# A four-layer graph network on eight cores: layouts made on the host, the values of layer 0 made first, and new instruction orders on every engine

## The chip, the cores and the metric

The kernel runs on the 8 cores of one Trainium2 chip. Every core runs the same program on its own 2 of the 16 batches; no core waits for another. The metric is the device time in microseconds (us) of the slowest core. Within a core, TensorE (PE, with its weight loads as PEld), VectorE (DVE), ScalarE (ACT), GpSimd (POOL) and SyncE (SP, which here only issues DMAs) run side by side and meet at semaphores.

## The reference, cut to what matters

x is (16, 512, 256), adj is (512, 512), 0 or 1. Four layers follow each other, each as `x = layernorm(x + layer(x))`:

```python
# layer 0
q, k, v = x @ Wq.T, x @ Wk.T, x @ Wv.T
rel = adj.T * (q @ k.T)
rel = rel / norm(rel, axis=2)
layer0 = rel @ v
# layer 1: graph convolution with the degree-normalized adj
layer1 = (dinv * adj * dinv) @ (x @ W1) + b1
# layer 2: three steps of a gated unit; a = adj @ h feeds the gates z, r and the candidate hv
h = (1 - z) * h + z * hv
# layer 3: attention of 8 heads, masked by adj
layer3 = softmax(q @ k.T / sqrt(32) + (adj - 1) * 1e9) @ v @ Wo + bo
```

## The kernel before, in words

**Precision.** Most products are done in three passes (`mm3`, lines 1093 to 1096): each fp32 operand is split into a high part in fp32r (a copy, made by ACT) and a low part (the difference, made by DVE or POOL), and high x high, low x high and high x low are summed in PSUM. So between two products stands a chain: PE writes PSUM, ACT copies the high part (`..._hi`), DVE subtracts for the low part (`..._lo`), PE goes on. Transposes are PE instructions against an identity, in plain fp32.

**Order.** There is no planner in the kernel: each of the blocks `sync`, `gpsimd`, `scalar`, `vector` and `tensor` is a hand-written list of calls, executed in that order, with a wait on a semaphore ahead of what it needs. The two batches of a core (b = 0, 1) are interleaved so that one has work on PE while the other is being split or normalized.

**Start.** SP issues all loads in a row (lines 265 to 281): Wk and Wq of layer 0, x transposed of batch 0, Wv, adj, x, then batch 1, then the weights of layers 2, 1, 3, ten small bias loads. `adj_n` is adj as rows, 1 MB. On PE, 14 transposes of the identity (L1385) come first, then `g0` = the product of Wq and Wk (L1390), the transpose of Wv (L1116), and `y_of(0)`.

**Layer 0.** Per batch: `y = g0 x` (L1163), `gram` = the 512x512 scores (24 passes of 512 columns), then DVE masks them with adj (`rel_of`), ACT and DVE split them (`rel_hi`, `rel_lo`), and PE makes `u_of` = x.T rel (24 passes of 512 columns); u is split again by ACT and DVE and `o_of` = u.T Wv (24 passes of 256 columns) gives the layer's output. The row norms go another way: ACT squares rel (`rel_squares`), POOL adds four tiles into one (`squares`, L336 and L338), PE sums over partitions (`squares`, L1202), DVE copies, POOL takes the power -1/2 (L342). x in natural layout is split by POOL for u (`split_x`, L326, L330).

**The first two norms.** `sums_and_means` (DVE, L786) adds the input and sums rows, ACT squares around the mean (L503), DVE adds eps, POOL takes the root (`rstd_of`, L347), DVE scales (`scaled_x1`, L809), ACT and DVE split (L510, L815), and `t_of` = adj x1 (L1124, 16 passes of 512 columns) begins layer 1. POOL meanwhile normalizes x1 itself (`plus_bias`, L368: four instructions with a mean and a root per partition) and adds the bias (L359).

**Setup on PE.** adj is transposed on PE (16 transposes, L1148), and so are the five gate weights of layer 2 (20 transposes, L1116). ACT copies and DVE subtracts each result, from PSUM.

**Layer 2** has three steps of gathers (`a_of`), gate products (`u3_of`, `w4_of`, `w5_of`, `wd_of`, `u5_of`) and back-transposes (`hn_of`, L1285). **Layer 3** goes in 32 groups g per core (8 heads x 2 pairs of query tiles x 2 batches). A group is two scores (`score`, L1337), two masked copies with their maximum (`masked`, DVE L915), two exponentials (ACT L568), a reciprocal (DVE L921), two scalings (POOL L402), eight transposes (`probs_T`, L1350), a copy of each half to SBUF (ACT L575, DVE L927), and one quarter of the product with the values of the four heads before (`values`, L1368). The order is a loop over g: scores run exactly five groups ahead (AHEAD), and `values` for four key tiles is cut in four pieces, one for each group:

```python
            for g in range(ALL):
                probs_T(g)
                if g + AHEAD < ALL:
                    score(g + AHEAD)
                ...
                if g >= 4:
                    values(g // 4 - 1, PIECES[g % 4] if g // 4 < LAST else LAST_PIECES[g % 4])
```

The heads of batch 1 (`x3T_of`, `qk_of`, `v_of`) are fed in at fixed groups. After the last group come the last output products and a norm on DVE and POOL.

## Time and profile before

| | |
|---|---|
| device time, three runs | 301.81, 302.38, 303.08 us, median 302.38 |
| profiled execution, the slowest core (core 1) | span 299.5 us from the first to the last instruction |
| the eight cores' spans in it | 297.3 to 299.5 us |
| mean granted TensorE clock of the cores | 0.967 to 0.979 of full speed |
| what stands between the median and that span | 302.38 - 299.5 = 2.9 us |
| instructions of core 1 | 4656, of which 1604 matmuls or transposes on PE |
| read from HBM | 7.61 MB |

The profile gives the profiled execution's own time as this span. The numbers of the sections below are all of core 1 and of that execution, in us from its first instruction. "Busy" of PE counts overlapping, pipelined matmuls, so the distance from one start to the next says more than the duration.

### The profile page before, as it was taken

What the parts mean: (1) busy time and instruction counts of PE and PEld (TensorE: products, weight loads), DVE (VectorE), ACT (ScalarE), POOL (GpSimd) and SP (SyncE); (2) the same over time, 40 slices, a digit from 0 to 9 for tenths busy, and PEclk for the clock granted to TensorE, in tenths of its full rate; (3) what the DMA queues carried; (4) which work ended last, traced back from release to release, by engine and by line L of the source; (5) the groups of instructions that cost most, each with busy time, mean ns of one, the idle gap of its engine ahead of it and who ended that gap; (6) DMA issues with size and microseconds to landing.
All of it is one profiled execution on the core that took longest, in us unless ns stands there. A gap on an engine that the chain in (4) does not pass through costs nothing.

```text
span 299.5 us, 4656 instructions; the slowest of 8 cores (297.3 to 299.5 us)
## 1 busy us (share of the span) xinstructions
PE 278.1 (93%) x1604; PEld 216.8 (72%) x1604; DVE 221.9 (74%) x515; ACT 160.5 (54%) x339; POOL 117.4 (39%) x140
## 2 busy tenths in 40 slices
PE   7697997989999999999999999998699999999990
PEld 6586785878788788887888878775676677666680
DVE  0479589986687719894365948968998977999665
ACT  1347644355437543372333613546798888999510
POOL 1075968951812018000000002005589553766341
PEclk9799997989999999999999999999699999999998
DMA  7997200000000000000000000069541830840013
GB/s 165 312 306 198 38 1 1 2 0 0 3 0 0 3 0 2 0 0 0 2 0 0 0 2 0 0 135 197 128 105 24 191 72 17 176 90 3 2 35 105
DMA packets 13863, 17.35 MB, mean 58 GB/s; under 512 B 3600, under 2 KB 8464, under 8 KB 13840
## 3 DMA queue, kind: packets, MB, share of 16 engines
q1 hardware_dynamic: 13840, 17.05, 23.2%
q8 instruction: 13, 0.21, 0.3%
q14 instruction: 10, 0.08, 0.1%
HBM read 7.61 MB, written 1.05 MB: 29 GB/s over the span
## 4 chain that ended last, share of the span: by engine, by line
PE 64%; DVE 14%; POOL 5%; SPq 4%; ACT 4%; DMA 4%; issue 3%; POOLq 0%; DVEq 0%; ACTq 0%
PE ps L1094 11%; PE ps L1096 11%; PE ps L1095 11%; PE ps L1350 10%; PE ps L1124 10%; PE ps L1368 5%; PE ps L1337 4%; DMA sc<-in_L_gnn_u_w 4%; SPq L276 2%; ACT fa L503 1%; POOL rstd L347 1%; DVE stats L873 1%; PE ps L1285 1%; DVE xn L820 1%; SPq L271 1%
## 5 line engine op out<-in xcount | busy, mean ns | idle before, releaser
L347 POOL TENSOR_TENSOR rstd<-veps,mhalf 128x2 f32<-128x2 f32 x16 | 11.7, 730 | 112.2 <-DVE veps L879 94.8
L402 POOL TENSOR_SCALAR sc<-sc,rsum 128x512 f32<-128x512 f32 x64 | 43.5, 694 | 25.0 <-DVE rsum L921 25.0
L568 ACT ACTIVATE sc<-sc,nmax 128x512 f32<-128x512 f32 x64 | 45.7, 719 | 2.3 <-DVE nmax L915 2.3
L915 DVE CUSTOM_DVE_ANT_0 sc<-ps,mask 128x512 f32<-128x512 f32 x64 | 41.6, 684 | 1.5 <-PE ps L1096 1.5
L1350 PEld LDWEIGHTS ps<-ident,sc 128*128 128x128 f32 x256 | 29.0, 145 | 14.8 <-issue 7.0
L1350 PE MATMUL ps<-ident,sc 128*128 128x128 f32 x256 | 36.8, 287 | 3.0 <-DVE fa L927 1.5
L1124 PE MATMUL ps<-adjT,ra 128*128 128x512 f32 x128 | 33.1, 414 | 2.3 <-DVE ra L815 2.3
L750 DVE TENSOR_TENSOR ra<-ps,ra 128x512 fp32r<-128x512 f32 x24 | 16.2, 688 | 23.0 <-ACT ra L466 22.9
L1124 PEld LDWEIGHTS ps<-adjT,ra 128*128 128x128 f32 x128 | 24.8, 198 | 8.9 <-issue 3.1
L466 ACT CAST ra<-ps 128x512 fp32r<-128x512 f32 x24 | 13.7, 592 | 27.3 <-PE ps L1124 22.8
L1094 PE MATMUL ps<-ra,W_u 128*128 128x512 f32 x48 | 19.4, 404 | 0.2 <-DVE ra L845 0.2
L1368 PE MATMUL ps<-fa,vf 128*32 128x256 f32 x192 | 19.2, 389 | 0.0
L927 DVE COPY fa<-ps 128x512 f32<-128x512 f32 x24 | 16.4, 683 | 3.7 <-PE ps L1350 3.1
L1096 PE MATMUL ps<-ra,W_w 128*128 128x512 f32 x48 | 19.1, 397 | 0.0
L1096 PE MATMUL ps<-ra,W_u 128*128 128x512 f32 x48 | 19.0, 396 | 0.0
L1094 PE MATMUL ps<-ra,W_w 128*128 128x512 f32 x48 | 19.0, 396 | 0.0
L1095 PE MATMUL ps<-ra,W_w 128*128 128x512 f32 x48 | 18.9, 395 | 0.0
L1095 PE MATMUL ps<-ra,W_u 128*128 128x512 f32 x48 | 18.9, 394 | 0.0
L532 ACT ACTIVATE fa<-ps,cols 128x512 f32<-128x512 f32 x12 | 8.3, 690 | 16.1 <-PE ps L1096 16.1
L575 ACT COPY fa<-ps 128x512 f32<-128x512 f32 x24 | 14.0, 585 | 4.8 <-PE ps L1350 4.4
L1094 PE MATMUL ps<-ra 128*128 128x512 f32 (+1 forms) x40 | 16.3, 415 | 0.0
L856 DVE SCALAR_TENSOR_TENSOR fa<-fa 128x512 f32<-128x512 f32 x12 | 10.7, 888 | 6.9 <-ACT fa L526 6.9
(201 smaller groups left out, 704.7 us busy)
## 6 DMA issues: line engine op xcount, KB each, us to landing
ra<-ra SPq DMA_DIRECT2D x32, 128.0 KB, 2.4
adjT<-ra SPq DMA_DIRECT2D x32, 128.0 KB, 2.4
sc<-in_L_gnn_w_w SPq DMA_DIRECT2D x3, 512.0 KB, 11.0
fa<-in_x_T SPq DMA_DIRECT2D x2, 512.0 KB, 9.7
adj_n<-in_adj SPq DMA_DIRECT2D x1, 1024.0 KB, 10.4
fa<-in_x SPq DMA_DIRECT2D x2, 512.0 KB, 12.4
out<-xn SPq DMA_DIRECT2D x3, 256.0 KB, 2.2
sc<-in_L_gnn_u_w SPq DMA_DIRECT2D x2, 256.0 KB, 11.2
```

What stands on the lines that cost most here:

```text
L347: pool.tensor_tensor(rstd[:, b, k, half(c)], veps[:, b, k, half(c)], mhalf[:, 0:2], ALU.pow).then_inc(ln_r[b], 1)
L402: pool.tensor_scalar(SC[:, s % RING], SC[:, s % RING], rsum[:, s:s + 1], 1.0, ALU.mult, ALU.mult).then_inc(nrm, 1)
L568: nc.scalar.activation(SC[:, s % RING], SC[:, s % RING], ACT.Exp, bias=nmax[:, s:s + 1], scale=-1.0, accum_out=esum[:, s:s + 1]).then_inc( ...
L750: TT(dst[:, L, d], ps[:, bank + d], f32(dst[:, H, d]), ALU.subtract).then_inc(tile_l[b], 1)
L915: nc.vector.tensor_tensor_reduce(out=SC[:, s % RING], in0=ps[:, scores_of(g) + u], in1=mask[:, 2 * pair + u], scale=-1.0, scalar=3.0e38, o ...
L927: nc.vector.tensor_copy(pT[g % SLOTS][:, half(1)], two(PT_BANK[1])).then_inc(pt_c[1], 1)
L1094: mm(dst, w_h, m_h, start=first, stop=False, skip_group_check=again)
L1095: mm(dst, w_l, m_h, start=False, stop=False, skip_group_check=again)
L1096: return mm(dst, w_h, m_l, start=False, stop=last, skip_group_check=again)
L1124: ins = mm(ps[:, bank + q, :], xs[:, p, s, q * P:(q + 1) * P], adjT[:, H, s], start=s == 0 and p == H, stop=s == NT - 1 and p == L)
L1350: ins = nc.tensor.transpose(two(PT_BANK[c])[:, a, u * P:(u + 1) * P], SC[:, (2 * g + u) % RING, kt * P:(kt + 1) * P], ident[:, :])
L1368: ins = mm(ps[e * HD:(e + 1) * HD, out_bank(m), hf * 2 * P:(hf + 1) * 2 * P], vf[:, b, kt, head * HD:(head + 1) * HD], pT[(4 * m + e) % SL ...
```

## The change

Nothing of what is computed changes, except that layer 0 takes its product in another order. Five things are done:

1. **Layouts on the host.** The host brings every input into the order of SBUF: partition first, then tiles. Transposed copies of adj (1 MB more to load), of Wv and of the five gate weights come from the host, so the 16 + 20 + 4 transposes on PE with their results in PSUM are gone; ACT and DVE split these from SBUF. Loads that belong together are one DMA (Wk with Wq, u3 with u5, q, k and v, the eight bias columns, the two bias rows); x transposed of batch 0 comes in two halves. SP waits in its queue before two loads: for g0 on PE before u3 and u5, and for adj's low part before q, k and v, as the staging space is shared.
2. **Values first.** Layer 0 makes v = x Wv (`values_0`) from the split transposed x, before the scores are masked, and then `o_of` = rel.T v: 4 x 4 tiles x 3 passes of 256 columns. `u_of`, its splits and the split of natural x on POOL are gone; v is split by ACT and DVE instead. Per batch that is 24 + 48 passes of 256 columns in place of 24 of 512 and 24 of 256.
3. **Warming.** 9 matmuls of the identity (two passes each) stand before g0 in place of 14 transposes, and 14 more between g0 and y. y is cut in a part that needs only the high part of x, and one that needs the low.
4. **Orders.** Every engine's list is written out call by call in halves and quarters. In the first two layers the norms go half by half through POOL: root, x1 of this half, then the root of the other half. The row sums of adj move from DVE to ACT. In layer 2 the order of steps 1 and 2 stays; in step 0 of batch 0 `u5_of` goes before `wd_of`.
5. **Attention.** Scores, masks and exponentials are placed one by one, at most about five groups ahead, in an irregular order; `values` comes as two key tiles at a time in every second group. A mask waits until the transposes have read the buffer it overwrites.

```diff
-    WARM_UP = 14
+    WARM_UP, WARM_ON = 9, 14
-    PIECES = ((0,), (1,), (2,), (3,))
+    PIECES = ((), (0, 1), (), (2, 3))
...
-            for dst, src in ((stk0, wk0), (stq0, wq0)):
-                sp.dma_start(dst, rows(src)).then_inc(w0_in, 16)
-            sp.dma_start(XT[0], xtv[0]).then_inc(xt_in[0], 16)
-            sp.dma_start(stv0, rows(wv0)).then_inc(wv0_in, 16)
-            sp.dma_start(adj_n[:, :, :], rows(adj)).then_inc(adj_in, 16)
-            sp.dma_start(XIN[0], xv[0]).then_inc(x_in[0], 16)
-            sp.dma_start(XT[1], xtv[1]).then_inc(xt_in[1], 16)
-            sp.dma_start(XIN[1], xv[1]).then_inc(x_in[1], 16)
...
+            sp.dma_start(st0, w0).then_inc(w0_in, 16)
+            for d in range(DT):
+                sp.dma_start(XT[0][:, d], x_t[0][:, d]).then_inc(xt_in[0], 16)
+            sp.dma_start(stv0, wv0).then_inc(wv0_in, 16)
+            sp.dma_start(adj_n[:, :, :], adj).then_inc(adj_in, 16)
+            sp.dma_start(XT[1], x_t[1]).then_inc(xt_in[1], 16)
+            sp.dma_start(XIN[0], x[0]).then_inc(x_in[0], 16)
+            for dst, src in ((st4, w4), (st3, w3), (st5, w5)):
+                sp.dma_start(dst, src).then_inc(w2_in, 16)
+            sp.dma_start(mask[:, :, :], adj_t).then_inc(adjT_in, 16)
+            sp.wait_ge(g0_ps, 1)
...
+            sp.dma_start(stus, us).then_inc(us_in, 16)
+            sp.dma_start(st1, w1).then_inc(b_in, 16)
+            sp.dma_start(XIN[1], x[1]).then_inc(x_in[1], 16)
...
+            sp.dma_start(sto, wo).then_inc(w3_in, 16)
+            sp.wait_ge(adjT_l, 2)
...
+            sp.dma_start(mask[:, 0:3, :].rearrange("p k (a d) -> p (k a) d", a=DT), qkv).then_inc(w3_in, 16)
...
+            def x1_norm(b, c):
+                gp.wait_ge(ln_r[b], root_at(0, c))
+                gp.wait_ge(x1s_f[b], c + 1)
+                settle(gp)
+                for s in (2 * c, 2 * c + 1):
+                    ins = pool.tensor_scalar(xg[b][:, s], xg[b][:, s], mv[:, b, 0, s, 0:1], rstd[:, b, 0, s:s + 1],
+                                             ALU.subtract, ALU.mult)
+                ins.then_inc(x1_r[b], 1)
...
+            constants()
+            degree_roots()
+            squares(0, 0)
+            squares(0, 1)
+            w4_sum()
+            all_squares(0)
+            w3_sum()
             row_norms(0)
...
+            w3_less_w4()
+            rstd_of(0, 0, 0)
+            x1_norm(0, 0)
+            rstd_of(0, 0, 1)
+            x1_norm(0, 1)
+            w5_sum()
+            w1_low()
+            plus_bias(0, 0)
+            squares(1, 0)
+            squares(1, 1)
+            plus_bias(0, 1)
+            all_squares(1)
...
+            def masked(s):
...
+                if s >= RING:
+                    dve.wait_ge(pt_ps, 2 * ((s - RING) // 2) + 2)
...
+            flag_copy()
             rel_of(1, 0)
+            gate_weights("w4")
+            x1s_lo(0, 0)
+            scaled_x1(0, 1)
             rel_of(1, 1)
+            x1s_lo(0, 1)
+            rel_lo(1, 0)
+            rel_lo(1, 1)
+            values_lo(1, 0)
+            values_lo(1, 1)
...
-            def u_of(b, tiles):
-                pe.wait_ge(xs_l[b], 1)
-                for s in tiles:
-                    if s % 2 == 0:
-                        pe.wait_ge(rel_l[b], s // 2 + 1)
-                    for q in range(DT):
-                        c = slice(q * P, (q + 1) * P)
-                        ins = mm3(ps[:, 4 * b + q, :], XNS[b][:, H, s, c], XNS[b][:, L, s, c], RELH[b][:, s], RELL[b][:, s],
-                                  s == 0, s == NT - 1)
...
+            def busy(times):
+                for _ in range(times):
+                    mm(ps[:, CROW_BANK, 0:P], ident[:, :], ident[:, :], start=True, stop=True)
...
+            def values_0(b, c):
+                pe.wait_ge(xT_l[b], 2)
+                pe.wait_ge(setup_l, 2)
+                if b == 1:
+                    pe.wait_ge(rel_f[1], 1)
+                natural_tiles(two(VALUE_BANK[b] + c), HTS[b], W["wv0"], c).then_inc(va_ps[b], 1)
...
+            def o_of(b, s):
+                if s == 0:
+                    pe.wait_ge(va_l[b], 2)
+                if s % 2 == 0:
+                    pe.wait_ge(rel_l[b], s // 2 + 1)
+                for t in range(NT):
+                    c = slice(t * P, (t + 1) * P)
+                    ins = mm3(natural(4 * b + 2)[:, t], RELH[b][:, s, c], RELL[b][:, s, c], XNS[b][:, H, s], XNS[b][:, L, s],
+                              s == 0 and t % 2 == 0, s == NT - 1, True)
...
+            busy(9)
+            g0()
+            busy(14)
+            y_high(0, 0)
+            y_high(0, 1)
+            values_0(0, 0)
+            y_low(0, 0)
+            y_low(0, 1)
+            values_0(0, 1)
+            gram(0, 0)
+            gram(0, 1)
+            gram(0, 2)
+            gram(0, 3)
+            y_high(1, 0)
+            y_high(1, 1)
+            y_low(1, 0)
+            y_low(1, 1)
+            o_of(0, 0)
+            o_of(0, 1)
+            o_of(0, 2)
+            o_of(0, 3)
+            squares(0)
             gram(1, 0)
...
+            flag()
+            lo_words = flag_value()
+            values_0(1, 0)
+            values_0(1, 1)
             t_of(0)
...
+            o_of(1, 0)
+            o1_of(0, 0)
+            o_of(1, 1)
+            o1_of(0, 1)
             squares(1)
...
+            hn_of(1, 2, 0)
+            hn_of(1, 2, 1)
             score(0)
+            score(1)
+            score(2)
+            qk_of(0, 3)
             v_of(0, 0)
             score(3)
             score(4)
...
+            score(5)
+            score(6)
+            score(7)
+            v_of(0, 1)
+            probs_T(0, 0)
+            probs_T(0, 1)
+            probs_T(1, 0)
+            score(8)
```

## Rows read from the trace of the kernel before

**Rows 1.** The page: busy time, share of the span and instructions of each engine

```profile
PE 278.1 (93%) x1604; PEld 216.8 (72%) x1604; DVE 221.9 (74%) x515; ACT 160.5 (54%) x339; POOL 117.4 (39%) x140
```

**Rows 2.** Windows by stage: length, each engine's busy time, PE clock, DMA share, GB/s

```profile
0.00:11.20 11.20, 7.01 (x27) 5.83 (x27) 1.83 (x2) 2.93 (x4) 0.76 (x8) 0.94 0.80 201
...
21.50:47.50 26.00, 21.66 (x123) 17.76 (x122) 20.57 (x43) 14.70 (x30) 17.96 (x16) 1.00 0.33 82
47.50:69.40 21.90, 20.89 (x109) 18.43 (x109) 20.50 (x48) 9.76 (x19) 16.04 (x14) 0.84 0.00 1
...
102.20:190.20 88.00, 87.79 (x401) 70.68 (x399) 57.88 (x95) 34.81 (x57) 9.51 (x7) 1.00 0.00 1
...
205.60:220.00 14.40, 10.84 (x54) 8.75 (x54) 13.12 (x43) 10.77 (x28) 8.76 (x13) 0.76 0.69 149
220.00:292.20 72.20, 71.70 (x622) 48.94 (x619) 61.10 (x178) 57.01 (x141) 44.08 (x64) 1.00 0.31 69
```

**Rows 3.** Waits of PE: for whom, us in total, times, longest

```profile
PE ps L1116 <- DMA sc<-in_L_gnn_Wv: 2.5, 1, 2.5
PE ps L1124 <- DVE ra L815: 2.3, 2, 2.1
PE ps L1116 <- POOL sc L390: 1.6, 1, 1.6
```

**Rows 4.** Windows: two of the stretches at the low clock (columns as rows 2)

```profile
10.00:13.40 3.40, 3.27 (x9) 2.47 (x10) 1.72 (x3) 0.59 (x1) 0.00 (x0) 0.51 1.01 371
47.50:50.90 3.40, 3.40 (x8) 2.75 (x9) 3.35 (x4) 1.73 (x3) 3.40 (x4) 0.50 0.00 0
```

**Rows 5.** Timeline of PE: start, duration, line, tiles, shape, count

```profile
4.63 2.83 PE L1390 MATMUL ps<-sc,xn 128*128 128x256 f32 x8
...
11.18 0.77 PE L1094 MATMUL ps<-ra,W_g 128*128 128x512 f32 x1
...
28.41 0.39 PE L1095 MATMUL ps<-ra 128*128 128x512 f32 x1
28.64 0.39 PE L1096 MATMUL ps<-ra 128*128 128x512 f32 x1
...
102.07 1.03 PE L1285 MATMUL ps<-ident,fa 128*128 128x128 f32 x8
```

**Rows 6.** The chain that ended last, in order of time: start, duration, what

```profile
34.02 1.29 POOL fa L338
...
38.34 0.91 DVE xn L786 x4
...
44.03 0.71 POOL rstd L347
...
47.50 5.54 PE ps L1124 x16
...
277.10 0.57 PE ps L1368 x8
...
278.10 0.12 PE ps L1096
...
279.27 0.87 PE ps L1350 x8
280.14 1.00 PE ps L1368 x16
```

**Rows 7.** Weight loads of the 256-column passes of layer 1, by line and form

```profile
L1094 PEld LDWEIGHTS ps<-W_w,ra 128*128 128x128 f32 x16 | 3.0, 188 | 0.1
```

**Rows 8.** Timeline of POOL: x1 normalized, batch 0 and batch 1

```profile
46.97 7.05 POOL L368 TENSOR_SCALAR xn<-xn,mv,rstd 128x256 f32<-128x256 f32 x4 [1.00 <-DVE fa L809]
...
75.79 5.11 POOL L368 TENSOR_SCALAR xn<-xn,mv,rstd 128x256 f32<-128x256 f32 x4 [1.17 <-DVE fa L809]
```

**Rows 9.** Timeline of DVE in the attention: first mask, fifth copy of probabilities

```profile
198.24 0.69 DVE L915 CUSTOM_DVE_ANT_0 sc<-ps,mask 128x512 f32<-128x512 f32 x1 [0.44 <-PE ps L1096]
...
221.80 0.67 DVE L927 COPY fa<-ps 128x512 f32<-128x512 f32 x1
```

More of the change, by code:

```diff
@@ new lines, in _ @@
+            score(17)
+            probs_T(4, 0)
+            x3T_of(1, 1)
+            probs_T(4, 1)
+            score(18)
+            score(19)
+            score(20)
+            score(21)
+            probs_T(5, 0)
+            probs_T(5, 1)
+            qk_of(1, 0)
+            score(22)
+            score(23)
+            values(0, 0)
+            values(0, 1)
+            probs_T(6, 0)
+            probs_T(6, 1)
+            qk_of(1, 1)
+            score(24)
+            probs_T(7, 0)
@@ L1512, with rows, batches @@
     nc = bacc.Bacc("TRN2", target_bir_lowering=False, num_devices=CORES, dynamic_dma_scratch_size=2048)
-    x = np.asarray(inputs["x"])
+    given = {name: np.asarray(a) for name, a in inputs.items()}
+    x, adj = given["x"], given["adj"]
     mine = x.shape[0] // CORES
-    split = {"x": x, "x_T": x.transpose(0, 2, 1)}
+    def rows(*arrays):
+        return np.concatenate([a.reshape(-1, P, a.shape[-1]).transpose(1, 0, 2) for a in arrays], axis=1)
+    def batches(a):
+        return a.reshape(a.shape[0], -1, P, a.shape[-1]).transpose(0, 2, 1, 3)
@@ L1516 @@
+    split = {"x": batches(x), "x_T": batches(x.transpose(0, 2, 1))}
     cores, args = [{} for _ in range(CORES)], []
-    for name in _INS:
+    for name in ["x", "x_T", "adj", "adj_T", "w0", "wv0_T", "w1", "w3_T", "w4_T", "w5_T", "us_T", "qkv", "wo",
+                 "bias_cols", "bias_rows"]:
         for c in range(CORES):
-            a = split[name][c * mine:(c + 1) * mine] if name in split else np.asarray(inputs[name])
+            a = split[name][c * mine:(c + 1) * mine] if name in split else shared[name]
@@ new lines @@
+    return out.transpose(0, 2, 1, 3).reshape(x.shape)
```

2130 lines of the change are left out of this document (1302 added, 828 removed).

## The prediction

> **What bounds the kernel now.** I read the page first, then the windows by stage, PE's waits, PE's timeline, the chain of waits, and the POOL and DVE timelines. PE is busy 93% of the span, DVE 74% [rows 1], so the question is where PE is not at full pace. The windows tell [rows 2]. In steps 1 and 2 of layer 2 (102 to 190) PE lacks 0.2 us in 88: the change, which leaves that order alone, can win nothing there. From 220 to 292 PE lacks 0.5 us in 72, so only less PE work helps. The loose stretches are 21.5 to 47.5 (4.3 us idle), 47.5 to 69.4 (1.0 us idle, clock 0.84) and the front of the attention, 205.6 to 220 (3.6 us idle, clock 0.76). PE's waits name the causes: Wv's landing 2.5 us, the split of x1 2.3, the gate sums on POOL 1.6 [rows 3]. After such idling the trace grants the low level, 1.2 of 2.4 GHz, for 3.4 us at a time: at 10.0 after the wait for Wv, at 47.5 after the wait for x1 [rows 4]. PE is busy all through the second, so it costs 3.4/2 = 1.7 us.
>
> **Part 1, the first two layers.** I count from the first pass of y(0) at 11.18 to hn_of of batch 0 at 102.07 [rows 5]: 90.9 us. Steady pitches: 0.23 us for 512 columns (28.41 to 28.64) [rows 5], 0.12 for 256, 0.87/8 = 0.11 for a transpose [rows 6]. Work before: 192 passes of 512 in products and 64 in four gathers, 256 x 0.23 = 58.9; 96 of 256, 11.5; 52 transposes, 5.7; two groups of row sums and the constant row, each put at about the price of a group of eight transposes, 2.9 with the flag; together 79.0. So 11.9 us are idle or slow.
>
> Removed: 16 + 20 transposes, 4.0 us (the 4 of Wv lie before the count). Exchanged: 48 passes of 512 (11.0 us) for 96 of 256 (11.5), +0.5. Columns are the same, weight loads double. That no load shows is read from the other passes of 256 columns, which load new weights each time (0.19 us a load in layer 1 [rows 7]) and still follow each other at 0.12 (the output product at 278.10 [rows 6]). New work 75.5 us, 3.5 less.
>
> Start: y needs g0's two parts and the high part of x; its low part is no longer ahead of it (a DVE pass of 1.2 us goes). But 14 matmuls of two passes stand in PE's queue behind g0. No row has them; nearest is the transpose, also 128 columns in fp32, so 28 x 0.11 = 3.0 us at full clock, 6.0 at half. g0 ran from 4.63 to 7.46 [rows 5] and should end near 7.5 again, so y starts at 10.5, or 13.5 if the clock is still low. I take 10.5, since PE no longer idles there: 0.7 earlier, and the slow stretch at 10.0 is left out.
>
> Then the new list, walked with the durations of the chain [rows 6]: about 1 us a DVE or ACT step on two tiles, 1.3 a POOL sum, 0.7 a root. y(0) 12 x 0.23 and v(0) 24 x 0.12 bring PE to 16.2, gram(0) 24 x 0.23 to 21.7, as before. y(1) fills the masking to 24.5, o_of(0) takes 48 x 0.12 to 30.2. The last split of rel ends at 25.5, the first square at the same time, then four sums on POOL at 1.3 each: 30.6, so the row sums wait 0.5. gram(1) ends at 37.1. The DVE list has flag_copy (behind PE's flag at 37.2) ahead of rel_of(1, 0), 1.2 us, and values_0(1) waits for the latter: 39.0, 1.6 idle, done at 41.9. Beside it runs the norm: row sums copied 31.7, root of the norms 32.9, mean 34.3, squares 35.4, root 36.3, scaled half 0 37.3. **POOL becomes a link:** root of half 0, then x1_norm of half 0, then root of half 1. Two such instructions took 7.05/2 = 3.5 us in batch 0 and 5.11/2 = 2.6 in batch 1 [rows 8]; before, they ran behind both roots and delayed nobody. I take 3.0: 40.3, the second root 41.0, scaled 41.9, a mask of batch 1 on DVE 43.1, and half 1 of x1 is split at 43.7, where PE could use it at 42.8: 1.0 idle. t_of(0) ends at 46.6 (before 47.5 + 5.5 = 53.0 [rows 6]). Behind it: 0.8 waiting for the split of v(1), queued behind rel_lo on DVE; 1.2 for POOL's squares(1), queued behind w5, w1 and the bias; 2.8 around the first transposes of h, whose norm is queued behind mean_0(1) on DVE. With 0.6 of small waits the idle time is 8.5, in place of 11.9. hn_of then starts at 10.5 + 75.5 + 8.5 = 94.5: **7.6 us earlier**, of which 0.7 is the start, 3.5 work, 3.4 waits.
>
> The Trainium skill ("GPSIMD Engine Reference", Key points) says that POOL shares its SBUF interfaces with DVE and contends with DVE instructions with two inputs; by the rule the slow price holds wherever DVE is busy. Held to the dear price on both batches, it would make the sum 0.5 us smaller for each of the two roots. The trace agrees so far as the dearer four ran in the stretch where DVE is busy 20.5 of 21.9 us [rows 2].
>
> Moved at no cost: splits of adj and gate weights read SBUF, same sizes; row sums go to ACT, hidden by gram(0) (24 x 0.23 = 5.5 us, in which ACT's list has only a split of v and of x(1)); without that cover 4 x 0.6 = 2.4 us would stand ahead of the splits of rel. POOL loses x's splits. The loads: 8.2 MB in place of 7.3. adj's transpose ends the first 5.75 MB; with 2.0 MB by 11.2 and then 371 or 201 GB/s [rows 2, 4] it lands at 21 to 30, and its split is due at 42, before t_of(0). SP's wait for g0 (7.5) holds u3, u5, W1 and x(1), none needed before 30; its wait for adj's low part (31) holds q, k, v, needed from 95 on. Both cost nothing; past 38 every us of adj.T would cost t_of one. The mask's new wait is for transposes five groups back, done before the scores it masks are issued: nothing, and 0.1 a mask on DVE if not.
>
> **Part 2, front of the attention.** DVE rules it: 13.1 of 14.4 us busy [rows 2]. Its first mask starts at 198.24 and its fifth copy of probabilities at 221.80 [rows 9]. In the new list score 0 stands ahead of the last key product (6 x 0.23 = 1.4 us), so the first mask can start 1.4 earlier, at 196.8. The stretch of 23.6 us holds 18 masks at 0.69, 5 copies at 0.67 and, by hand, 5 us of norms and splits: 20.7, so about 2.9 of waits could go too, 4.3 in all. PE still idles there and may still fall to the low clock. I take **3.0**, nearer the upper end since more scores stand ready ahead of the masks; the ends are 0 and 4.3.
>
> **Part 3, pieces of values.** One key tile costs 0.57 (8 passes), two in a row 1.00 instead of 1.14 [rows 6]: 0.14 saved. m = 0 to 5 are cut in four before and in two pairs after: 12 x 0.14 = 1.7; m = 6 loses one pair, 0.14. **1.5**, all on PE, the bound from 220 on. DVE is busy 61 of 72 us there, so it has room for 1.5. The tail after PE's end stays; outputs leave in rows twice as long, 0 to 0.3, taken as 0.
>
> **Sum.** 7.6 + 3.0 + 1.5 = 12.1. The profiled span 299.5 becomes 287.4; with the 2.9 between span and median, 290.3.
>
> **The rivals.**
> A. *Loose first layers.* The stalls I count let the clock fall again, as 2.1 us of waiting did at 47.5 [rows 3, 4]; two stretches at 1.7 us and small change. For: every stall above is of 1 to 2.8 us. Against: before, half of them passed at full clock. Gain 3.8 instead of 7.6: 294.1. With 13.5 as the start it would be 297. Chance 0.17.
> B. *The attention gives nothing.* DVE's list is as full as before and a mask placed early delays a copy. Only part 1 and the pieces count: 302.4 - 9.1 = 293.3. Chance 0.12.
> C. *Nearly no stalls in the first layers.* POOL's pair costs 2.4, queues fit: 4.5 of the 8.5 us idle go: 285.8. For: PE has other work at each point. Chance 0.14.
> D. *Slower.* The irregular attention order: PE, DVE, ACT and POOL each keep a fixed list, and where one list has a score or mask a place too early, PE waits for a buffer. Before, such waits came to 3.6 us at the front and 0.5 from 220 on [rows 2]. From 0.45 us in each of 27 groups (12.1 us) it eats the whole gain; at 0.6 it gives 306.5. Against: from 220 on DVE has 11 us of slack in 72, ACT 15. Chance 0.05.
> E. *Weight loads show.* If 48 extra loads of 0.19 us [rows 7] stood open, 9 us: 299.3. The pitch of 0.12 [rows 6] speaks against. Chance 0.02. By the Trainium skill ("TensorE: Matmul & The Clock Gate", The mechanism, and LDWEIGHTS for the price) a weight load overlaps running matmuls only where row groups differ, which here is nowhere; at that page's 128/1.2 = 107 ns a load the estimate is 5.1 us more, 295.4. The trace disagrees.
> F. *It doesn't do what it says.* Loads land no sooner and adj.T lands late enough that t_of starts at 47.5 as before: about no change, 302. Chance 0.02.
>
> **How the numbers follow.** The forecast, 290.3, has 0.48. A measurement of this kernel can tell 0.5% (1.5 us) from no change. The range runs from 283.5 (C, with 4.3 in part 2 and a quicker tail) to 297.0 (A and B together, 4 to 5 us kept). Faster by over 0.5%: forecast, A, B, C, E, less 0.01 of their edges, 0.92; within 0.5%: F and those edges, 0.03; slower: D, 0.05.
>
> **What would show it.** Right: 3.5 us less PE work; y(0) at 10 to 11 with the clock at 1.0; t_of(0) starting near 42 and broken in two; hn_of(0) near 94.5; the first mask near 189 and the fifth copy near 211; two-tile values at 1.00; PE full from there. Wrong: y(0) after 12, PE waits on DVE or POOL above 10 us in the first 90, or waits that recur in every group of the attention.

## The result, and the profile after

The changed kernel takes 304.6 us (302.65 to 305.5, four runs), 1.0069 of the kernel before, 95% interval 1.0038 to 1.0101. Once more on another chip, in the run e8 below, it took 1.0061 (1.0035 to 1.0088). It is slower by 0.6 to 0.7%, where 290.3 us, 4% faster, was forecast; 304.6 lies outside the range of 283.5 to 297.0. In some executions of e4 to e7 and e9 to e11, and in one of the kernel before, two to six cores were granted a mean clock of only 0.80 to 0.89; such executions are left out of the times below, and e11, which has no other, is read by its cores that were not held so.

The page of the profiled execution (302.65 us, span 300.9) has these lines, beside [rows 1]. It is the fastest of the four: the slowest cores of the other three span 302.2 to 303.4, and no trace of them was kept, so the lines explain why nothing was won, but not all of the 0.7%.

```profile
span 300.9 us, 4800 instructions; the slowest of 8 cores (296.8 to 300.9 us)
PE 275.6 (92%) x1644; PEld 221.3 (74%) x1644; DVE 219.5 (73%) x512; ACT 162.8 (54%) x347; POOL 113.1 (38%) x137
PE 69%; DVE 10%; POOL 8%; SPq 4%; issue 4%; DMA 3%; ACT 1%; POOLq 0%; DVEq 0%
```

PE has 2.5 us less busy time and the span is longer. The same line of the kernel before is

```profile
PE 64%; DVE 14%; POOL 5%; SPq 4%; ACT 4%; DMA 4%; issue 3%; POOLq 0%; DVEq 0%; ACTq 0%
```

By engine SP's queue and the DMAs have about the same share of the chain that ended last. By line they have not: before, it was the loads (SPq L276 2%, the landing of a gate weight 4%); now it is the stack transfers of the attention, which copy q and k of one head after the other within SBUF (SPq L295 4%, `DMA adjT<-ra` 3%). The windows by stage show where PE is not at full pace (columns: length, busy time of PE, PEld, DVE, ACT, POOL, PE clock, DMA share, GB/s):

```profile
11.20:37.90 26.70, 26.51 (x155) 22.95 (x154) 19.87 (x29) 16.17 (x30) 11.00 (x8) 1.00 0.69 226
37.90:70.00 32.10, 24.17 (x140) 20.53 (x139) 27.88 (x74) 17.58 (x39) 23.39 (x19) 0.89 0.03 11
70.00:100.80 30.80, 30.80 (x148) 25.45 (x149) 21.35 (x49) 16.11 (x35) 11.72 (x12) 1.00 0.00 1
100.80:194.00 93.20, 92.99 (x427) 75.13 (x425) 64.01 (x105) 37.64 (x62) 10.72 (x10) 1.00 0.00 1
194.00:225.00 31.00, 25.39 (x150) 19.29 (x148) 25.89 (x79) 22.25 (x56) 15.02 (x22) 0.89 0.64 136
225.00:293.50 68.50, 66.12 (x586) 48.81 (x578) 54.87 (x161) 49.63 (x125) 38.95 (x56) 0.98 0.30 67
```

Two stretches have most of the loss. From y(0) at 11.27 up to 37.9 the kernel is as good as forecast: full clock, 0.2 us idle in 26.7. Then PE idles 7.9 us in 32, at a mean clock of 0.89, and hn_of of batch 0 starts at 100.8 (before 102.07 [rows 5]; the middle core has 100.8 in both kernels). The second is the front of the attention, 5.6 us idle in 31 at 0.89. Another 2.4 us are idle from 225 on.

**From 30 to 61 us.** The timelines of DVE, POOL and PE (start, duration, engine, line, tiles, shape, count, idle time before and its releaser):

```profile
30.11 4.56 DVE L933 TENSOR_TENSOR adjT<-mask,adjT 128x1024 fp32r<-128x1024 f32 x2
34.60 0.15 DVE L1011 COPY ssq<-ps 128x4 f32<-128x4 f32 x1
...
40.27 1.20 DVE L1002 TENSOR_TENSOR fa<-ps,adj_n 128x1024 f32<-128x1024 f32 x1
...
44.50 0.16 DVE L1038 TENSOR_TENSOR rsd<-rstd,dinv 128x2 f32<-128x2 f32 x1 [1.82 <-POOL rstd L344]
```

```profile
30.07 1.29 POOL L336 TENSOR_TENSOR fa<-fa 128x512 f32<-128x512 f32 x1
31.32 2.27 POOL L374 TENSOR_TENSOR sc<-sc 128x512 f32<-128x512 f32 x1
...
40.43 3.34 POOL L352 TENSOR_SCALAR xn<-xn,mv,rstd 128x256 f32<-128x256 f32 x2 [1.18 <-DVE fa L1040]
43.74 0.72 POOL L344 TENSOR_TENSOR rstd<-veps,mhalf 128x2 f32<-128x2 f32 x1
45.63 4.89 POOL L352 TENSOR_SCALAR xn<-xn,mv,rstd 128x256 f32<-128x256 f32 x2 [1.17 <-DVE fa L1040]
...
52.35 1.71 POOL L386 TENSOR_TENSOR W_w<-vf,W_w 128x512 fp32r<-128x512 f32 x1
```

```profile
38.65 0.19 PE L1609 MATMUL ps<-ones,inexact 128*1 128x1 f32 x2 [0.59 <-DVE inexact L937]
41.62 0.55 PE L1496 MATMUL ps<-W_wv,ra 128*128 128x256 f32 x1 [2.78 <-DVE fa L1002]
...
45.95 1.09 PE L1519 MATMUL ps<-adjT,ra 128*128 128x512 f32 x4
...
54.12 0.39 PE L1496 MATMUL ps<-W_w,ra 128*128 128x256 f32 x1 [1.74 <-POOL W_w L386]
...
61.12 1.02 PE L1604 MATMUL ps<-ones,fa 128*128 128x1 f32 x8 [0.94 <-POOL fa L336]
```

DVE takes 4.56 us to split adj.T, and only then copies the row sums, which PE had made by 32.5. The norm of batch 0 starts 2.9 us later than I had walked it. Rel_of(1, 0) (L1002), which lets values_0(1) start, stands behind it and behind the flag, and PE waits 2.78 us; at 44.50 DVE waits for a root that POOL could not take up while it ran x1_norm; at 54.12 PE waits for the low part of W1, which stood behind both x1_norms.

**From 208 to 224 us**, the chain in order of time (start, duration, what; the lines left out are eleven more SPq L295 of 0.60 and small pieces):

```profile
206.65 2.42 PE ps L1755 x12
209.07 0.48 PE ps L1743 x2
209.62 0.60 SPq L295
210.27 0.60 SPq L295
...
218.23 0.60 SPq L295
218.87 0.60 SPq L295
219.51 4.04 DMA adjT<-ra
223.60 0.73 PE ps L1743 x2
```

Scores from 8 on read q and k from four stacks, one for each of four heads, and the stacks are filled twice per batch, each by four transfers. Score 9 has read the first stack at 209.6; only then may SP issue the transfers of the second filling, 16 of them, issued from 209.62 to 219.51 (0.66 us from one to the next), and the last takes 4.04 us to land. Score 22 waits for it at 223.60, 14 us after score 9. No order of DVE or PE alone shortens this much: with the landing of 2.4 us that such transfers mostly take it would be 12.4. And score 9 stood behind 12 transposes of the first probabilities. The same chain comes again before score 54 (it ends at 266.44 in this trace). By waits (us in total, times, longest), `PE ps L1743 <- DMA adjT<-ra: 4.5, 4, 1.8` heads PE's list, where [rows 3] had Wv.

### The profile page after: what moved, and what is told of

Read it like the earlier page. It is cut to its first block, busy times and chain, and to the rows that moved or that the text cites. A ratio compares the mean times of both kernels' runs of the same rounds, so it can differ in the third digit from the quotient of the medians.

```text
span 300.9 us, 4800 instructions; the slowest of 8 cores (296.8 to 300.9 us)
## 1 busy us (share of the span) xinstructions
PE 275.6 (92%) x1644; PEld 221.3 (74%) x1644; DVE 219.5 (73%) x512; ACT 162.8 (54%) x347; POOL 113.1 (38%) x137
## 4 chain that ended last, share of the span: by engine, by line
PE 69%; DVE 10%; POOL 8%; SPq 4%; issue 4%; DMA 3%; ACT 1%; POOLq 0%; DVEq 0%
PE ps L1496 13%; PE ps L1498 13%; PE ps L1497 12%; PE ps L1519 8%; PE ps L1755 8%; SPq L295 4%; PE ps L1772 4%; PE ps L1743 4%; DMA adjT<-ra 3%; POOL xn L352 3%; PE ps L1541 2%; PE ps L1692 1%; DVE xn L1015 1%; POOL fa L332 1%; DVE stats L1090 1%
## 5 line engine op out<-in xcount | busy, mean ns | idle before, releaser
L344 POOL TENSOR_TENSOR rstd<-veps,mhalf 128x2 f32<-128x2 f32 x16 | 11.8, 738 | 94.1 <-DVE veps L1096 84.6
L1755 PEld LDWEIGHTS ps<-ident,sc 128*128 128x128 f32 x256 | 30.8, 147 | 8.1 <-issue 3.1
L1519 PE MATMUL ps<-adjT,ra 128*128 128x512 f32 x128 | 31.9, 400 | 0.6 <-DVE ra L1059 0.4
L1519 PEld LDWEIGHTS ps<-adjT,ra 128*128 128x128 f32 x128 | 23.7, 188 | 7.3 <-DVE ra L1059 0.9
L987 DVE TENSOR_TENSOR ra<-ps,ra 128x512 fp32r<-128x512 f32 x20 | 13.5, 688 | 20.3 <-ACT ra L555 20.1
L555 ACT CAST ra<-ps 128x512 fp32r<-128x512 f32 x20 | 11.4, 585 | 23.5 <-PE ps L1519 23.3
L1496 PE MATMUL ps<-ra 128*128 128x256 f32 (+2 forms) x56 | 19.1, 359 | 2.0 <-DVE nmax L1131 1.8
L1497 PE MATMUL ps<-ra 128*128 128x256 f32 (+2 forms) x56 | 18.2, 342 | 0.0
L1498 PE MATMUL ps<-ra 128*128 128x256 f32 (+2 forms) x56 | 18.1, 340 | 0.0
L1772 PE MATMUL ps<-fa,vf 128*32 128x256 f32 x192 | 17.0, 385 | 0.0
## 6 DMA issues: line engine op xcount, KB each, us to landing
adj_n<-in_adj SPq DMA_DIRECT2D x1, 1024.0 KB, 10.1
```

Of the source, the lines that this page charges most:

```text
L987: TT(dst[:, L, d], ps[:, bank + d], f32(dst[:, H, d]), ALU.subtract).then_inc(tile_l[b], 1)
L1496: mm(dst, w_h, m_h, start=first, stop=False, skip_group_check=again)
L1497: mm(dst, w_l, m_h, start=False, stop=False, skip_group_check=again)
L1498: return mm(dst, w_h, m_l, start=False, stop=last, skip_group_check=again)
L1519: ins = mm(ps[:, bank + q, :], xs[:, p, s, q * P:(q + 1) * P], adjT[:, H, s], start=s == 0 and p == H, stop=s == NT - 1 and p == L)
L1755: ins = nc.tensor.transpose(two(PT_BANK[c])[:, a, u * P:(u + 1) * P], SC[:, (2 * g + u) % RING, kt * P:(kt + 1) * P], ident[:, :])
```

## The experiments

Measured by each kernel's trace on all eight cores, as the middle core (all cores): the start of hn_of of batch 0, the time from the last hn_of to PE's end, and the span. The ratio is to the kernel before on the same chip.

```
kernel                    ratio (95%)              hn_of start         hn_of end to PE's end   span
before                    1                        100.8 (100.2-102.3)  94.6 (94.3-95.0)       298.8 (297.3-299.5)
changed                   1.0069 (1.0038-1.0101)   100.8 (100.4-102.9)  97.0 (95.2-99.3)       299.0 (296.8-300.9)
e8 changed, again         1.0061 (1.0035-1.0088)   102.4 (100.5-103.0)  96.9 (94.6-98.6)       300.2 (297.6-301.2)
e1 old attention order    1.0020 (1.0006-1.0033)   101.1 (99.9-102.8)   94.3 (93.9-94.7)       298.5 (296.8-299.8)
e2 scores 8, 9 early      0.9981 (0.9969-0.9992)   102.2 (100.8-103.5)  95.0 (93.6-95.5)       297.7 (296.5-299.9)
e3 flag late              1.0148 (1.0114-1.0181)   102.9 (100.9-104.6)  96.6 (95.3-97.7)       300.9 (297.1-302.7)
e4 roots first            1.0006 (0.9975-1.0037)   100.7 (99.8-101.5)   95.9 (95.2-98.3)       298.4 (296.1-299.0)
e5 adj.T apart            1.0005 (0.9978-1.0032)   100.7 (98.6-101.0)   96.2 (94.1-96.9)       297.5 (295.4-298.4)
e6 lists rewritten        297.9, 298.7 us           98.0 (96.8-98.5)    95.8 (95.4-98.0)       294.9 (293.9-296.7)
e7 = e6 + e2              0.9786 (0.9756-0.9815)    97.6 (97.3-98.7)    93.9 (93.1-95.0)       292.5 (292.2-293.5)
e9 = e6 + old order       297.6 us                  97.7 (96.7-99.7)    93.1 (93.0-93.7)       293.6 (292.7-295.8)
e10 = e7 + masks          294.3, 294.6 us           97.2 (96.8-98.6)    93.3 (92.9-93.9)       291.9 (291.3-292.5)
e12 = e10 + fill + x1     0.9654 (0.9628-0.9681)    94.1 (93.4-94.8)    93.2 (93.0-93.9)       288.3 (287.8-289.0)
```

The changed kernel itself starts hn_of at 100.8 on one chip and 102.4 on another, so a step of one us in that column alone says little. The ratio is over all executions of a run, the other columns are from the trace of one; where fewer than three count, their times stand in place of a ratio. In e1 and e9 the last key product of batch 0, 1.4 us, stands ahead of the last hn_of, in the others of this change behind it: their third column has to be read 1.4 higher.

**e1.** On the four engines, from the last part of layer 2 on, the order of the loops of the kernel before, with the values in single pieces.

> The changed kernel with its first two layers and layer 2 as they are, and with the attention of the kernel before on all four engines: score, mask, exponential and copies in one fixed pattern per group, five groups ahead, one piece of values a group. Theory (the new attention order is what gives the gain back, by waits for the stacked q and k): the waits of the score matmuls for DMA go (4.5 us in four waits in the changed kernel), PE ends 94.6 us after the last transposes of h, as before, so at about 290 in place of 291.4 on the middle core, and the time is 301.5 to 303.5. Rival (the new order is no worse than the old one, the first layers alone disappoint): 304.6 or more, as what the pairs of value pieces save is lost too.

302.0 us, 1.002 of before, 0.4 to 0.5% under the changed kernel: 1.2 to 1.5 us, in the range of the theory. On its slowest core no score waits for a stack; those 4.5 us of waits are gone. With the 1.4 added, hn_of's end to PE's end is 95.7 against 96.9. So the new order costs 1.2 us net, and with what its pairs of values save (1.0, below) some 2 us gross.

**e2.**

```diff
 score(7)
+score(8)
+score(9)
 v_of(0, 1)
```
and on DVE masked(8) and masked(9) ahead of prob_copy(0).

> The changed kernel with four calls moved: scores 8 and 9 on PE directly behind score 7, ahead of the second half of V and of the first transposes of probabilities; their masks on DVE ahead of the first copy of probabilities. Theory (SP's queue is the bound of the front: 16 stack transfers of 0.64 us each that may only start once score 9 has read the old stack, then 2.4 to 4 us to land, then score 22): score 9 at 204 in place of 209.1, the last stack lands at 218.5 in place of 223.6, score 22 no longer waits, and the time falls by 2 to 3 us to 301.5 to 302.6. Rival (DVE is the bound of the front, its masks and copies fill it): scores 8 and 9 come earlier, but score 22 is held by DVE in place of the transfers, 304 to 305.

301.0 us, 0.8% under the changed kernel: the size expected, by another way. The ratio, 0.9981 (0.9969 to 0.9992), is the first below 1. Score 9 starts at 205.5 (middle core; 208.9 in the changed kernel) and not at 204, and the last stack does not land at 218.5. The chain of its slowest core:

```profile
212.39 0.48 PE ps L1743 x2
212.94 0.61 SPq L295
...
219.53 0.60 SPq L295
220.18 4.37 DMA adjT<-ra
224.59 0.50 PE ps L1743
```

The first stack's four transfers are now done early, and the other twelve hang on score 11, which still stands behind transposes. Against e8, group 6 of the transposes comes 1.6 us earlier, and another 1.0 is won where the same chain comes again. The rival, DVE as the bound of the front, fails: score 22 still waits for a transfer, and the time fell. SP's queue as the bound is shown; my date for it overlooked that each stack waits for its own score.

**e3.**

```diff
 mean_0(0, 1)
+rel_of(1, 0)
 squared_sums(0, 0, 0)
...
 values_0(1, 1)
+flag()
+lo_words = flag_value()
 t_of(0)
```
The first two lines and `squared_sums` are DVE's, the rest PE's, where flag and flag_value stood ahead of the values before; on DVE the split of W4 changes places with flag_copy.

> The changed kernel with the flag of the low words taken off the way: the first masking of batch 1 stands on DVE directly behind the means of batch 0, the flag's matmul and its reading stand on PE behind the values of batch 1. Theory (the flag's chain ahead of the masking holds values of batch 1 back): those values start at 39.3 to 39.8 in place of 41.6, at full clock, and end at 42.5 in place of 45.95. But what t_of needs next is the second half of x1, which hangs on POOL (the second root behind x1_norm), so that PE now waits 1 to 3 us there: hn_of of batch 0 starts 0 to 1.5 us earlier than 100.8 and the time is 303 to 304.6. Rival (the flag was the bound of this stretch): hn_of at 97.5, time 301.3.

305.9 us, 0.8% slower than the changed kernel, outside the theory's 303 to 304.6 and against the rival. hn_of of batch 0 starts at 102.9 and not 0 to 1.5 us before 100.8. Of the theory the start of the values (39.77) and the wait of 1 to 3 us behind them hold; that the move would cost nothing does not. PE on the slowest core:

```profile
39.77 0.36 PE L1496 MATMUL ps<-W_wv,ra 128*128 128x256 f32 x1 [1.49 <-DVE fa L1002]
...
43.90 1.17 PE L1519 MATMUL ps<-adjT,ra 128*128 128x512 f32 x4 [0.93 <-DVE ra L1045]
48.30 2.07 PE L1519 MATMUL ps<-adjT,ra 128*128 128x512 f32 x4 [3.23 <-DVE ra L1045]
```

The masking takes 1.2 us on DVE between the means and the variance sum, so x1 comes later still, and t_of now waits 3.23 us in its middle for the second half of it: the norm of x1 is the bound of this stretch, and what stands ahead of it is paid in full.

**e4.** On POOL, and for batch 1 rstd_of(0, 1, 1) likewise:

```diff
 rstd_of(0, 0, 0)
+rstd_of(0, 0, 1)
+w1_low()
 x1_norm(0, 0)
-rstd_of(0, 0, 1)
 x1_norm(0, 1)
```

> The changed kernel with POOL's list alone changed: both roots of a batch ahead of x1_norm, and the low part of W1 ahead of it too. Theory (POOL's x1_norm as a link costs by itself only what stands behind it: the 1.74 us wait for W1 and the low clock after it): second half of x1 split at 44.5 in place of 47.2, hardly used as PE is not there before 45.9; W1's wait of 1.74 goes, and with it perhaps 1.7 of low clock: hn_of at 97.5 to 99, time 301.5 to 303. Rival (POOL's total is the bound, so a later x1_norm holds back the squares of batch 1 and mean_1): hn_of within 0.5 of 100.8, time 304 to 305.

301.7 us, 0.5 to 0.6% under the changed kernel, with intervals that just touch. W1's wait is gone, and on the slowest core a wait of 3.0 us, up to 58.62, has come for the squares of batch 1: POOL ran x1_norm until 50.2 and the squares until 58.5. hn_of starts at 100.7, as the rival said and not at 97.5 to 99, so the first layers won nothing. The time is the theory's and not the rival's 304 to 305; where behind hn_of it was won (95.9 in place of 96.9 in the third column) this run does not show.

**e5.**

```diff
 adjacency_low(0)
+squares_copy(0)
 adjacency_low(1)
-squares_copy(0)
```
and on POOL w3_sum() behind row_norms(0).

> The changed kernel with two calls moved: POOL's sum of the halves of W3 (1.3 us) stands behind the root of the row norms, so that POOL is free while DVE splits the second half of adj.T; and DVE copies the row sums between the two halves of that split. Theory (while POOL and DVE both want SBUF for two inputs they take turns, instruction by instruction: each half of the split, 1.1 us of work, took 2.3 because a POOL sum of 1.3 ran inside it): the second half takes 1.2 in place of 2.31, the row sums are copied at 32.5 in place of 34.6, the means end at 36.3 in place of 38.1, the second half of x1 is split 1.5 to 2 us earlier, values of batch 1 start at 40 in place of 41.6, hn_of of batch 0 at 99 to 100 in place of 100.8 and the time is 0.5 to 2 us shorter than the changed kernel's. Rival (a split with both inputs in SBUF takes 2.3 us by itself, whatever POOL does): both halves stay at 2.3, the means move by the swap alone, 1 us or less, and the time does not change.

301.7 us, 0.6% under the changed kernel: 1.5 us under e8 on the same chip, as expected, and hn_of at 100.7 in place of 102.4. Two dates of the theory were missed, as the means ended at 37.0 and not 36.3, and hn_of did not come at 99 to 100. DVE and POOL on core 4:

```profile
29.70 2.34 DVE L933 TENSOR_TENSOR adjT<-mask,adjT 128x1024 fp32r<-128x1024 f32 x1
32.10 0.16 DVE L1011 COPY ssq<-ps 128x4 f32<-128x4 f32 x1
32.18 1.21 DVE L933 TENSOR_TENSOR adjT<-mask,adjT 128x1024 fp32r<-128x1024 f32 x1
34.31 0.48 DVE L1015 SCALAR_TENSOR_TENSOR xn<-ps,rnorm,fa 128x256 f32<-128x256 f32 x1 [0.92 <-POOL rnorm L340]
```

```profile
29.67 1.29 POOL L336 TENSOR_TENSOR fa<-fa 128x512 f32<-128x512 f32 x1
32.35 1.93 POOL L340 TENSOR_TENSOR rnorm<-ssq,mhalf 128x4 f32<-128x4 f32 x1 [1.39 <-DVE ssq L1011]
```

The half beside a POOL sum takes 2.34, the half beside none 1.21, and on the other seven cores it is 2.33 to 2.34 and 1.21 to 1.22: the theory holds and the rival (2.3 us by itself) falls. Even the root of four numbers, 1.02 us in the changed kernel, takes 1.93 when it starts inside the split. The Trainium skill ("SBUF — State Buffer", Who interferes with whom) describes the port pair that DVE and GpSimd share as a lock held for a whole instruction, for which the other engine waits. The trace agrees: the split beside the sum takes about the sum's rest plus its own 1.2 (1.26 + 1.21 = 2.47, measured 2.34), and the root about the split's rest plus its own 1.0 (1.04 + 1.02 = 2.06, measured 1.93).

**e6.** DVE's new list between the adjacency and the values of batch 1; POOL and ACT as the expectation says; the wait for the splits of W5 and U5 moved from u3_of to w5_of.

```diff
 adjacency_low(0)
+squares_copy(0)
 adjacency_low(1)
-squares_copy(0)
 mean_0(0, 0)
 mean_0(0, 1)
+low_flag()
 squared_sums(0, 0, 0)
-low_flag()
-scaled_x1(0, 0)
+rel_of(1, 0)
 squared_sums(0, 0, 1)
 flag_copy()
-rel_of(1, 0)
-gate_weights("w4")
-x1s_lo(0, 0)
+scaled_x1(0, 0)
 scaled_x1(0, 1)
-rel_of(1, 1)
+x1s_lo(0, 0)
 x1s_lo(0, 1)
+rel_of(1, 1)
```

> The changed kernel with the lists of POOL, ACT and DVE between 30 and 70 us written again by the waits seen in its trace: the split of adj.T apart from POOL's sums; the first masking of batch 1 between the two variance sums of batch 0; the flag's matmul ahead of the values of batch 1 and its reading behind them; both roots, then the low part of W1, then x1_norm on POOL; nothing on DVE between the second root and x1; squares of batch 1 ahead of the second bias; the sums and splits of W5 and U5 after all that. Theory (what gave the first layers' gain back is the order of these three lists, not a resource): PE waits from 32 to 75 of 3 to 5 us in place of 10, full clock through most of it, hn_of of batch 0 at 95 to 96.5, time 299 to 300.5. Rival (POOL's total, 16 us of roots, norms, sums and splits between 38 and 54, is the bound in any order): hn_of at 98.5 to 100, time 301.5 to 303.5.

297.9 and 298.7 us, better than its theory in the time, while hn_of, at 98.0, is 2 us later than it: 3 to 4 us under the pair 100.8 and 102.4 and not the 5 expected. The run moves some twenty calls at once: it shows what the order of these lists cost, not which call it was. What is left between y(0) and hn_of is 8.5 us of waits and 3.1 of low clock (middle core).

**e7.** The edits of e6 and e2 together.

> The kernel of the run before with scores 8 and 9 moved ahead as well, which took 2.6 us off the changed kernel. Theory (the two faults are independent, as more than 100 us lie between them): the gains add, 296.5 to 298. Rival (what the front gains depends on the clock that the waits ahead of it leave): less than their sum, 298.5 to 300.5.

295.5 us, better than either case. e6 alone is 4.9 us under e8 and e2 alone some 2.5 under the changed kernel; together it is 7.7, so the two faults are independent. The spread of the spans over the cores falls from 4.8 us (mean of e8's executions) to 1.7.

**e8.**

> The changed kernel itself once more, on the chip of the three runs above, so that they are compared with it there: 1.005 to 1.009 of the kernel before.

303.2 us, 1.0061: as expected.

**e9.** e6 with the loops of e1, but PIECES in pairs.

> The rewritten lists of the first layers (as two runs before) with the attention of the kernel before on all engines, but with the values made in pairs of key tiles. Theory (the new attention order is worth something only once scores 8 and 9 are early; a fixed pattern never makes score matmuls wait long for the stacks): from the last transposes of h to PE's end 93.3 us (94.3 with single pieces, less 13 pairs at 0.08), PE's end 1 later than in the kernel with scores 8 and 9 ahead, time 296 to 297.5. Rival (the fixed pattern is as good or better): 294.5 to 295.7.

297.6 us, one execution; hn_of's end to PE's end is 93.1, where the theory had 93.3. PE's end is at 286.0, 1.0 after e7's 285.0, as the theory said, though e7 ran on another chip; by the third column, with the 1.4 added, it is 0.6. So once its stack chain starts early, the new order looks worth 0.6 to 1 us over a fixed pattern; before that it cost 1 to 2.

**e10.** On PE, and masked(3) behind masked(2) on DVE:

```diff
 score(2)
+score(3)
 qk_of(0, 3)
...
 score(40)
+score(41)
 v_of(1, 1)
```

> The kernel of the rewritten lists with scores 8 and 9 ahead, and three more calls moved: score 3 on PE behind score 2 and its mask on DVE behind mask 2, so that score 7 (which needs the bank of mask 3) no longer waits 2.1 us; score 41 on PE behind score 40, which starts the 16 stack transfers ahead of score 54 about 3.5 us earlier. Theory (both waits are made by the place of one call each): PE's two waits of 2.1 us at 197 and 1.9 at 258 go, 293 to 294.5 in place of 295.7. Rival (DVE is full at the front, so its next mask or copy is late instead; and at 258 the transfers are held by scores 43 to 47 in turn): 295 to 296.

294.3 and 294.6 us, in the theory's range. PE waits for no stack any more, so the 1.9 us before score 54 are gone; the 2.1 us at 197 are still 1.7, now at score 8 and again for a mask on DVE, so the rival has half of this run.

**e11.**

```diff
-busy(14)
+busy(9)
```

> The kernel of the run before with 9 instead of 14 matmuls between g0 and the first product y. In the changed kernel these 14 end at 11.27 while DVE has g0's low part ready at 10.34, so they hold y back by 0.9. Theory: y at 10.3 to 10.5, everything behind it 0.5 to 0.9 earlier, time 0.5 to 0.9 below the run before. Rival (the first products then meet the low clock, which doubles their time): y at 10.4, but gram of batch 0 ends no earlier, time within 0.3 of the run before or above it.

On the middle core y(0) starts at 10.1, in e10 at 10.4, at full clock: 0.3 earlier, not 0.5 to 0.9. The cores read span 291.3 on the mean of all executions, in e10 291.8: 0.5 to 0.6 us, the lower end of the theory.

**e12.** On DVE, and t_hi(0, 0) and t_hi(0, 1) ahead of rel_squares(1, 0) on ACT:

```diff
 values_lo(1, 1)
+t_lo(0, 0)
+t_lo(0, 1)
 rel_lo(1, 1)
-t_lo(0, 0)
-t_lo(0, 1)
...
-gate_weights("u3")
 bias_rows()
-bias_columns()
...
 squares_copy(1)
+gate_weights("u3")
...
 x2_lo(0, 1)
+bias_columns()
```

> The kernel of the run before with seven calls moved for the two largest waits left in the first layers: ACT and DVE split t of batch 0 directly behind t_of, ahead of batch 1's squares and of the split of its last masked tiles (PE waited 2.0 us at 47.3 for it); DVE takes the split of U3 and the bias columns out of the way of the second norm of batch 0 (PE waited 2.1 to 3.7 us at 58 to 60 for it). Theory (these too are queue positions): the first wait goes; of the second, 1 to 2 us go; hn_of of batch 0 at 93.5 to 95 in place of 96.4 on the cores at full clock, their spans 288 to 290 in place of 290.7 to 292, time 291 to 293. Rival (POOL's squares and second bias, done at 56, now set the norm and the row sums): hn_of within 1 of 96.4, spans 290 to 292.

291.2 us (290.75 to 293.2, six runs), 0.9654 of the kernel before: the fastest kernel of this study, with every instruction of the changed kernel but five fill matmuls. Its slowest core:

```profile
37.90:70.00 32.10, 27.62 (x162) 23.53 (x163) 30.11 (x78) 19.19 (x42) 23.38 (x21) 0.95 0.01 2
190.00:225.00 35.00, 31.45 (x203) 24.29 (x201) 31.36 (x97) 27.55 (x69) 18.32 (x27) 0.95 0.64 137
225.00:281.50 56.50, 55.45 (x514) 40.24 (x513) 47.76 (x141) 43.81 (x112) 35.89 (x52) 1.00 0.31 69
```

4.5 us idle from 37.9 to 70 in place of 7.9, with DVE busy 30.1 of 32.1: little room is left there. hn_of, at 94.1, is in the range of the theory. Between y(0) and hn_of this core has 6.9 us of waits and 1.6 of low clock.

## Why the prediction was wrong

**Start: off by 0.8.** y(0) came at 11.27, not 10.5. The 9 warming matmuls ahead of g0 (18 passes, 0.22 us each, twice the pitch of the later ones) held PE until 5.59, where g0 had started at 4.63, so it ended at 8.4, not 7.5; and the 14 fill matmuls (28 passes at 0.11) ran from 8.2 to 11.3 while g0's low part was ready at 10.3. e11, with 9 in place of 14, starts y 0.3 earlier.

**Less PE work: right.** By their steady pitches, the passes from y(0) to hn_of of batch 0 come to some 75.4 us, where 75.5 was forecast; the 256-column passes of the values follow each other at 0.12. With that rival E falls: no weight load stood open here. The rule of "TensorE: Matmul & The Clock Gate" (The mechanism) of the Trainium skill, as I had applied it, asked for 5.1 us more; the trace disagrees with that, at 0.12 us a pass.

**Less waiting in the first layers: wrong, and the larger fault.** From y(0) to hn_of are 89.5 us; less the 75.4 this leaves 14.1, in place of the 8.5 that I summed and of the 11.9 before. Measured as the distance from one pass to the next less its steady pitch, on the slowest core (us):

```
what PE waited for                   forecast   measured
row sums of batch 0                  0.5        0.35
values of batch 1 (flag, masking)    1.6        3.6
second half of x1                    1.0        0.3
split of v of batch 1                0.8        0.4
low part of W1                       0          1.9
squares of batch 1                   1.2        1.1
first transposes of h                2.8        2.0
small waits                          0.6        1.5
sum of waits                         8.5        11.2    (before: 7.7)
passes at the low clock              0          3.0     (before: 4.2)
```

So waits grew by 3.5 us against the kernel before, as much as the work shrank. The steps that failed:
- "Moved at no cost: splits of adj and gate weights read SBUF, same sizes." The split of adj.T moved from PSUM to SBUF. Before, it came in four passes of 512 columns, 2.6 us in all, and POOL's sum beside it cost it nothing:

```profile
25.34 1.28 DVE L697 TENSOR_TENSOR adjT<-ps,adjT 128x512 fp32r<-128x512 f32 x2
...
25.65 1.26 POOL L390 TENSOR_TENSOR sc<-sc 128x512 f32<-128x512 f32 x1 [4.21 <-DMA sc<-in_L_gnn_u_w]
```

  Now it takes 4.56 beside POOL's sums. My walk also had it due only at 42, while DVE's list has it ahead of the copy of the row sums, which therefore came at 34.6 in place of my 31.7. Everything on x1 hangs on that copy. e5 starts the means 1.6 us sooner.
- POOL's two x1_norm at 3.0: 3.34 and 4.89 were measured. I had the dear price in [rows 8] and the rule beside it, and took the mean of a cheap and a dear batch, though DVE was to be as full as in the dear one.
- Two waits were too small or missing: 3.6 for the values of batch 1, whose masking stood behind the late norm and the flag, and 1.9 for W1's low part behind the x1_norms. e3 and e4 show that neither is worth much by itself, since the next one in line takes its place; only e6 and e12, which set the whole chain of x1 ahead of all else, won 3 to 4 and 7 to 8 us (0.3 of the latter by e11's earlier start).
- The low clock, which the sum had at nothing: it was granted from 41.4 to 44.8 and from 55.0 to 58.5, as rival A had it. But in this trace it was not what lost the time. Core 3 of the same execution kept the full clock up to 203 and starts hn_of at 100.75, as core 4 does at 100.82; its waits are longer instead, 14.2 us. What PE waits for comes at a time that DVE and POOL set. In e8 hn_of starts at 102.5 to 103.0 on the four cores on which the low clock lasted twice as long, but at 102.1 and 102.3 also on two that had no more of it than core 4 here.

**Front of the attention: the wrong resource.** Counted from hn_of of batch 0, the first mask came 1.65 us earlier (I had 1.4) and the fifth copy of probabilities 2.2 (I took 3.0). So far the step stands. It failed in what comes next. "DVE rules it", says the prediction, and its sum counts DVE's masks, copies and waits alone; it holds nothing for the 16 stack transfers on SP, ten us of issues of which score 9 releases the first. Scores were moved ahead and behind in groups without that one, and at group 6 the gain had turned into 0.7 us of loss. From hn_of's end to PE's end the middle core takes 97.0 in place of 94.6, of which 1.4 is the moved product: 1.0 lost. Parts 2 and 3 were to win 4.5.

**Pairs of values: half mis-sized.** A pair takes 1.00, as read. But the eight transposes ahead of a pair take 0.97, and those ahead of none 0.79, in place of 0.85 twice: 2.76 in place of 2.84, 0.08 saved a pair and not 0.14, 1.0 in all and not 1.5. e1 and e9, the fixed pattern without and with pairs, differ by 1.2 in the third column, though not in that alone.

**The slowest core.** The sum was made for one core. In the profiled execution the middle core's span hardly moved, 298.8 to 299.0, and the slowest went from 299.5 to 300.9. Over all executions of e8's call the middle core is slower as well, 299.5 against 298.2 before, and the slowest 301.6 against 299.7: two thirds of the loss is on all cores, the rest is their spread. From 265 to 293.5, with the same passes, core 4 and core 5 of the changed kernel have:

```profile
265.00:293.50 28.50, 27.06 (x250) 20.30 (x250) 20.59 (x61) 15.58 (x40) 16.00 (x23) 0.94 0.04 12
265.00:293.50 28.50, 25.63 (x250) 18.87 (x250) 21.93 (x65) 15.46 (x40) 16.55 (x24) 1.00 0.06 20
```

Behind the wait for the second stack chain core 4 fell to the low clock and core 5 did not, and the time is the slowest's. In e8's trace three of the four slowest cores (2, 6 and 7) lost theirs elsewhere: low clock for 6.8 us at 40 and again at 60, where core 1, the fourth, had 3.4 at 41 and 55.

**The rivals.** Slower is the sign of D, but not its mechanism: no wait recurs in every group. What happened has the shape of A and B together, loose first layers and no gain in the attention, which I had put at the edge of the range, 297.0. It came out 7.6 us beyond that: A still kept 3.8 us of part 1, and on the middle core nothing was kept (hn_of at 100.8 in both kernels); B kept the 1.5 of the pairs, and 1.0 was lost; the rest is the spread of the cores. A was right that the low clock would come back, but on the slowest core that is not where the time went.

What is shown: that DVE and POOL take turns (e5), the norm of x1 as the bound of the first layers (e3, e6, e12), SP's stack chain as the bound of the front in the changed kernel (e1, e2, e10). Only argued: what each of the waits in the table would be worth by itself, and which of the calls that e6 moves won its 3 to 4 us.

## What to carry to other kernels

- The changed kernel took 1.0069 of the kernel before and e12 0.9654, with the same instructions but for five fill matmuls; the rest is the order of the lists. When all lists are set anew, find the one chain that each stretch hangs on (here ssq, root, mean, root, x1) and ask of each list what stands ahead of its links; an estimate that walks the lists should charge a queue's whole backlog, SP's above all: 16 issues took 9.9 us from the first to the last.
- An operand that moves from PSUM to SBUF changes the price of a DVE instruction where POOL is at work: from PSUM, 512 columns took 0.64 us beside a POOL sum; from SBUF, 1024 took 2.3 beside one and 1.2 without.
- Move one wait at a time and it comes back next door (e3, e4); judge a wait by what ends last behind it.

## What the runs showed of the hardware

- DVE and POOL taking turns by whole instructions reaches the small ones too: in the changed kernel two DVE steps on 4 columns, those of the degrees at L949 and L951, took 1.30 and 1.24 us beside POOL's sums of 1.3.
- A stack transfer mostly lands 2.4 us after its issue. The last of the 16 ahead of score 54 took 3.7 to 4.2 on all eight cores of the changed kernel, and 2.5 to 2.8 in e1 and e10. Why, no run here tells.
- The spread of the cores' spans, as the mean over the executions, was 3.1 us in the kernel before, 4.8 in e8, 1.7 in e7 and 1.4 in e10, where the waits are fewer; in e12, with fewer still, it was 2.6.
